# Stack copies moved from GpSimd's queue to SyncE's, and an earlier second weight load, in a post-norm attention + MoE block

## The chip, the cores and the metric

One Trainium2 chip, all 8 of its cores. The same program runs on each core: core 2b+h takes batch row b and half h of its tokens (512 query tokens, 1024 key tokens). Nothing is exchanged between cores. The metric is the device time of the slowest core in microseconds (us).

## The reference

Batch 4, 1024 tokens, width 256. First an attention layer, then a mixture-of-experts layer, each with a residual sum and a layer norm behind it:

```
qkv = x @ w_qkv.T + b_qkv                 # 16 heads of 16 features
scores = (q / 4) @ k.T + block_mask       # own block of 128, and global blocks 0
att = softmax(scores) @ v
x1 = layernorm(x + att @ w_out.T + b_out)
probs = softmax(x1 @ router_w + router_b); keep the top 8 of 64 experts, normalized
routed = sum_e gate_e * (silu(x1 @ w1_e + b1_e) @ w2_e + b2_e)   # hidden width 64
shared = sum over 2 experts, hidden width 512
out = layernorm(x1 + routed + shared)
```

Everything is float32; the kernel carries each operand as a float16 high part and a float16 low part and adds three products.

## The kernel before, in words

**Projections.** TensorE makes keys and queries for two "pairs" (0 and 1) of features and ScalarE (`qk_high`, line 462 and 466) and VectorE (`qk_low`, line 614 and 619) evict them from the accumulation memory as high and low parts: `kh`, `kl` for keys, `qmh`, `qml` (inside the tile `xk`) for queries.

**Stacks.** A score matmul contracts over a stack of 96 partitions: three copies of 32 (key high, key low, key high in `ks`; query high, high, low in `qz`), and two more partitions (`KROWS`, `KROWS`+1) that hold minus the row maximum. The copies are made by DMA, from on-chip memory to on-chip memory. The 16 heads are four "quads" (q = 0 to 3), each with two pairs. The copies are ordered in four groups (`STACK_GROUPS`): group 0 is quad 0 pair 0, group 1 quad 0 pair 1, group 2 quad 1 with both pairs, group 3 quads 2 and 3 with both pairs. A group has three key copies (`stack_keys`, line 339) and three query copies (`stack_queries`, line 348), of 64 KB each in groups 0 and 1, 128 KB in group 2, 256 KB in group 3. Group 0's keys and all queries are issued on SyncE's queue, the keys of groups 1 to 3 on GpSimd's.

**Ring.** For each quad TensorE first makes 12 score tiles whose maxima VectorE takes (`maxima`, lines 964 and 968; `maximum`, line 652), through a ring of three banks. The maxima of quads 0 and 1 (`MAX_LEAD` = 24) all stand ahead of the first scores. Two maxima into quad q+1, TensorE transposes quad q's maxima (`rows`, lines 976 and 978), VectorE turns them into two rows (`max_rows`, lines 660 to 665), and SyncE copies these into `qz` (line 373, two copies of 4 KB, tiles `braw` and `mrl`): "row q" from here on. The scores of quad q (`scores`, line 1011) wait for row q. Then ScalarE takes exponentials (line 493) and TensorE multiplies with the values (line 1022). Value projections (line 881 with `wah`, 16 half tiles) are put between the maxima of quads 0 and 1. SyncE issues in program order: the stacks, then row 0 to row 3. The first `normalize` of VectorE also waits until all stacks have landed, because it overwrites `kl`.

**Expert weights.** Ten groups of 1 MB (`w_ffn`) pass through two float32 buffers `graw0`, `graw1`. GpSimd loads and splits groups 0 to 5 into halves (`load_group`, line 400; `split_group`, lines 433 to 439) and issues the load of group g+2 once group g is split. From about 95 us on TensorE does the expert layer (line 881), 40 chunks, to the end.

Of the kernel before, what the change touches and what calls it, by code (L numbers as in the profile page):

```python
# [11 lines left out]
def post_ln_block_kernel(  # L12
# [139 lines left out]
    with ctx:  # L152
# [100 lines left out]
        s_high, s_low = sem("input_high_parts"), sem("input_low_parts")  # L253
        s_prj, s_vals = sem("projected"), sem("values_projected")
        s_qkh, s_qkl, s_v = sem("qk_high"), sem("qk_low"), sem("values_ready")
        STACK_LOADS = [6, 3, 3, 3]
        POOL_LOADS = [0, 3, 3, 3]
        s_stk = [sem(f"stacks_loaded{n}") for n in range(len(STACK_GROUPS))]
        s_key = [sem(f"keys_loaded{n}") for n in range(len(STACK_GROUPS))]
        s_row = [sem(f"max_rows_loaded{q}") for q in range(NQ)]  # L260
# [71 lines left out]
        def stack_keys(engine, group, signal):  # L332

            _, pairs = STACK_GROUPS[group]
            done = 3 * pairs[-1] + 1
            for part, places, ready in ((kh, (0, 2), s_qkh), (kl, (1,), s_qkl)):
                engine.wait_ge(ready, evicted[done])
                for to, rows, quads, pair in stack_rows(group, places):
                    engine.dma_start(ks[to, quads, pair, :], part[rows, pair, :]).then_inc(signal, 16)

        def stack_queries(engine, group, signal):

            _, pairs = STACK_GROUPS[group]
            done = 3 * pairs[-1] + 2
            for part, places, ready in ((qmh, (0, 1), s_qkh), (qml, (2,), s_qkl)):
                engine.wait_ge(ready, evicted[done])
                for to, rows, quads, pair in stack_rows(group, places):
                    engine.dma_start(qz[to, quads, pair, :, :], part[rows, pair, :, :]).then_inc(signal, 16)  # L348

        @block.sync  # L350
        def _(sp):
            for step, (is_weight, n) in enumerate(INPUT_SPLITS):
                if is_weight:
                    sp.dma_start(wa[:, :, W_COLS[n]], w_attn[:, :, W_COLS[n]]).then_inc(s_w[n], 16)
                else:
                    sp.dma_start(xk[:, :, X_HALF[n]], x_keys[:, :, X_HALF[n]]).then_inc(s_x[n], 16)
                if step == 1:
                    sp.wait_ge(s_bzero, 1)
                    for j in range(2):
                        sp.dma_start(braw[64 * j:64 * j + 2, :], bias_rows).then_inc(s_blo, 16)  # L360
            sp.dma_start(rwraw, router_w).then_inc(s_small, 16)
            sp.dma_start(b2raw, b2).then_inc(s_small, 16)
            sp.dma_start(bcol[:, :], hidden_bias).then_inc(s_small, 16)

            sp.wait_ge(s_pool, 2)
            stack_keys(sp, 0, s_stk[0])
            for group in range(len(STACK_GROUPS)):
                stack_queries(sp, group, s_stk[group])

            for q in range(NQ):  # L370
                sp.wait_ge(s_free, ring_index("rows", q) + 1)
                for j, part in enumerate((mrh, mrl[:, :])):
                    sp.dma_start(qz[KROWS + j:KROWS + j + 1, q, :, :, :], part).then_inc(s_row[q], 16)  # L373


            sp.wait_ge(s_gt32, 1)
            sp.dma_start(gate_rows, gate_t).then_inc(s_grow, 16)
            sp.wait_ge(s_grow, 16)
            sp.wait_ge(s_st, NSTEPS)
            for n in range(PE_GATES // 4, NR // 4):  # L380
                if n - PE_GATES // 4 == 4:
                    for g in range(POOL_GROUPS + 2, NG):
                        sp.wait_ge(s_wlow, NP * (g - POOL_GROUPS - 1))
                        sp.dma_start(graw[g % 2][:, :], w_ffn[g, :, :]).then_inc(s_late[g % 2], 16)
                if n - PE_GATES // 4 >= 4:
                    sp.wait_ge(s_hc, 4 * (n - 4) + 4)
                for a in range(2):
                    rows = gate_rows[8 * n + a:8 * n + 8:2, :]
                    sp.dma_start(spread[n % 4][HALF * a:HALF * a + HALF, :, :],
                                 rows.unsqueeze(0).to_broadcast([HALF, 4, Q])).then_inc(s_spread[n % 4], 16)  # L390

            for t in range(NT):
                sp.wait_ge(s_n2[t // 2], t % 2 + 1)
                sp.dma_start(out[:, t, :], y[:, t, :]).then_inc(s_out, 16)
            sp.wait_ge(s_out, NT * 16)

        @block.gpsimd
        def _(pool):
            def load_group(g):
                pool.dma_start(graw[g % 2][:, :], w_ffn[g, :, :]).then_inc(s_raw[g % 2], 16)  # L400

            def split_bias(cols, n):

                pool.tensor_scalar(braw[:, cols], braw[:, cols], SW, 1.0, ALU.mult, ALU.mult).then_inc(s_bstep, 1)
                pool.wait_ge(s_bstep, 3 * n + 1)
                pool.tensor_scalar(bpair[:, cols], braw[:, cols], 1.0, 1.0, ALU.mult, ALU.mult).then_inc(s_bstep, 1)
                pool.wait_ge(s_bstep, 3 * n + 2)
                pool.tensor_tensor(bpair[64:128, cols], braw[64:128, cols], bpair[64:128, cols], ALU.subtract)\
                    .then_inc(s_bstep, 1)
                pool.wait_ge(s_bstep, 3 * n + 3)  # L410


            pool.memset(ks[:, :, :, :].rearrange("p q c n -> p (q c n)").bitcast(f32), SROW_PAIR).then_inc(s_pool, 1)
            pool.wait_ge(s_pool, 1)
            pool.memset(qz[KROWS:128, :, :, :, :].rearrange("p q c e n -> p (q c e n)").bitcast(f32), 0.0)\
                .then_inc(s_pool, 1)
            pool.wait_ge(s_pool, 2)
            pool.wait_ge(s_blo, 2 * 16)
            split_bias(slice(0, B_OUT), 0)
            pool.wait_ge(s_x[1], 16)  # L420
            load_group(0)
            split_bias(slice(B_OUT, BW), 1)
            pool.memset(ident[:, :], 0.0).then_inc(s_pool, 1)
            pool.wait_ge(s_pool, 3)
            pool.affine_select(out=ident[:, :], in_=ident[:, :], compare_op=ALU.not_equal, fill=1.0,
                               base=0, pattern=[[-1, 128]], channel_multiplier=1).then_inc(s_pool, 1)

            def split_group(g):
                src, high, low = graw[g % 2], gh[:, g, :], gl[:, g, :]
                done = 3 * NP * g  # L430
                pool.wait_ge(s_raw[g % 2], 16 * (g // 2 + 1))
                for cols in W_PIECES:
                    pool.tensor_scalar(src[:, cols], src[:, cols], SW, 1.0, ALU.mult, ALU.mult).then_inc(s_split, 1)  # L433
                for n, cols in enumerate(W_PIECES):
                    pool.wait_ge(s_split, done + n + 1)
                    pool.tensor_scalar(high[:, cols], src[:, cols], 1.0, 1.0, ALU.mult, ALU.mult).then_inc(s_split, 1)  # L436
                for n, cols in enumerate(W_PIECES):
                    pool.wait_ge(s_split, done + NP + n + 1)
                    pool.tensor_tensor(low[:, cols], src[:, cols], high[:, cols], ALU.subtract).then_inc(s_split, 1)  # L439
                pool.wait_ge(s_split, done + 3 * NP)  # L440
                if g + 2 < NG:
                    load_group(g + 2)

            pool.wait_ge(s_pool, 4)
            for group in range(1, len(STACK_GROUPS)):
                stack_keys(pool, group, s_key[group])
            load_group(1)
            for g in range(POOL_GROUPS):
                split_group(g)

# [142 lines left out]
        def _(dve):  # L593
# [74 lines left out]
            def normalize(q, r):  # L668
                o = ps[:, ring_bank[r], :].rearrange("p (t g d) -> p t g d", t=NT, g=4)
                dve.wait_ge(s_ring, r + 1)  # L670
                if q == 0:
                    for n in range(len(STACK_GROUPS)):
                        if POOL_LOADS[n]:
                            dve.wait_ge(s_key[n], 16 * POOL_LOADS[n])
                    dve.wait_ge(s_stk[0], 16 * STACK_LOADS[0])
                dve.reciprocal(rc[q % 2][:, :, :], o[:, :, :, HD]).then_inc(s_rc, 1)
                dve.wait_ge(s_rc, q + 1)
                dve.tensor_tensor(att[:, :, 64 * q:64 * q + 64].rearrange("p t (g d) -> p t g d", g=4),
                                  o[:, :, :, 0:HD], rc[q % 2][:, :, :].unsqueeze(3).to_broadcast([128, NT, 4, HD]),
                                  ALU.mult).then_inc(s_free, 1)  # L680
# [622 lines left out]
```

## Time and profile before

| | |
|---|---|
| median of 3 runs | 213.65 us (212.29 to 213.69) |
| profiled execution, its own time | 211.48 us |
| its slowest core (core 5), span | 209.7 us |
| spans of the 8 cores | 205.4 to 209.7 us |
| TensorE busy | 177.5 us (85%) |
| VectorE, ScalarE, GpSimd busy | 121.1, 107.2, 79.2 us |
| chain that ended last | TensorE 68%, DMA 19%, VectorE 6% |

The chain of waits is followed back from the last instruction; a DMA's piece in it runs from issue to landing. The timeline gives each instruction's start, duration and, in brackets, how long its engine had idled and what ended that. Windows give busy time of each engine in a stretch, the granted TensorE clock as a share of 2.4 GHz, the busy share of the 16 DMA engines and what they moved.

### The profile page before, as it was taken

How to read it: one execution, taken by the hardware profiler on the slowest of the kernel's cores; microseconds unless marked ns; L12 is line 12 of the kernel's file. 1: busy time of each engine (PE TensorE's matmuls, PEld its weight loads, DVE VectorE, ACT ScalarE, POOL GpSimd, SP SyncE). 2: the span in 40 equal slices, each digit the busy share in tenths (PEclk: the TensorE clock that was granted, in tenths of full speed). 3: DMA queues.
4: the chain of work that ended last, by engine and by line, in shares of the span. 5: the costliest groups of instructions: out<-in, count | busy, mean ns of one | idle time of the engine just before them, and what ended most of it. 6: DMA issues, size and time to landing. Idle time of an engine off the chain costs nothing.

```text
span 209.7 us, 4151 instructions; the slowest of 8 cores (205.4 to 209.7 us)
## 1 busy us (share of the span) xinstructions
PE 177.5 (85%) x1684; PEld 118.3 (56%) x1684; DVE 121.1 (58%) x252; ACT 107.2 (51%) x165; POOL 79.2 (38%) x103
## 2 busy tenths in 40 slices
PE   0379955197998948998999999999999999999990
PEld 0025643073555534677767666666666666666680
DVE  5234876089879430166675327769778644444474
ACT  3245511006564825656995446766667544444452
POOL 8982699399999999940000000000000000000000
PEclk9999999679999996999999999999999999999999
DMA  5863499990605050504000399994763600000002
GB/s 146 174 229 135 105 183 213 213 254 4 206 0 205 0 206 2 202 17 186 3 0 0 47 227 210 210 232 131 248 131 71 129 0 3 0 0 3 0 0 100
DMA packets 9002, 23.21 MB, mean 111 GB/s; under 512 B 1348, under 2 KB 3140, under 8 KB 7704
## 3 DMA queue, kind: packets, MB, share of 16 engines
q1 hardware_dynamic: 7352, 13.19, 28.1%
q0 software_dynamic: 1632, 9.77, 15.4%
q8 instruction: 13, 0.21, 0.4%
q14 instruction: 5, 0.04, 0.1%
HBM read 19.11 MB, written 0.66 MB: 94 GB/s over the span
## 4 chain that ended last, share of the span: by engine, by line
PE 68%; DMA 19%; DVE 6%; SPq 2%; ACT 2%; issue 2%; DVEq 0%; ACTq 0%
PE ps L881 52%; DMA qz<-mrl 9%; DMA qz<-xk 6%; PE ps L891 5%; DMA xk<-x_keys 4%; PE ps L1011 3%; PE ps L1022 2%; SPq L348 1%; DVE mx L652 1%; PE ps L897 1%; PE ps L1161 1%; PE ps L964 1%; SPq L373 1%; DVE xk L619 1%; DVE ps L660 1%
## 5 line engine op out<-in xcount | busy, mean ns | idle before, releaser
L881 PE MATMUL ps<-gh,probs 128*128 128x256 f16 x320 | 54.4, 273 | 0.0
L881 PE MATMUL ps<-xh,gh 128*128 128x512 f16 (+1 forms) x172 | 47.8, 364 | 0.7 <-ACT xh L505 0.7
L537 ACT ACTIVATE wa<-ps,bcol 128x512 f32<-128x512 f32 x40 | 27.3, 686 | 34.1 <-PE ps L881 34.1
L881 PE MATMUL ps<-gl,probs 128*128 128x256 f16 x160 | 43.6, 273 | 0.0
L881 PEld LDWEIGHTS ps<-gh,probs 128*128 128x128 f16 x320 | 31.3, 98 | 11.3
L493 ACT ACTIVATE probs<-ps 128x1024 f32<-128x1024 f32 (+1 forms) x24 | 21.9, 952 | 15.5 <-PE ps L1011 15.5
L439 POOL TENSOR_TENSOR gl<-graw,gh 128x512 f16<-128x512 f32 x24 | 26.9, 1145 | 0.0
L652 DVE TENSOR_REDUCE mx<-ps 128x2 f32<-128x512 f32 x32 | 20.3, 679 | 10.3 <-PE ps L964 10.2
L881 PE MATMUL ps<-xh,gl 128*128 128x512 f16 (+1 forms) x86 | 24.3, 364 | 0.0
L881 PEld LDWEIGHTS ps<-xh,gh 128*128 128x128 f16 x172 | 16.6, 98 | 11.2 <-ACT xh L505 1.2
L767 DVE TENSOR_TENSOR probs<-xk,probs 128x512 f16<-128x512 f32 x32 | 21.9, 684 | 0.1
L548 ACT ACTIVATE probs<-xk 128x512 f16<-128x512 f32 x32 | 19.9, 623 | 3.2 <-DVE xk L762 3.2
L964 PE MATMUL ps<-ks,qz 128*128 128x256 f16 x64 | 11.9, 292 | 9.7 <-DMA qz<-xk 7.7
L762 DVE TENSOR_TENSOR xk<-wa,qz 128x512 f32<-128x512 f32 x16 | 11.1, 691 | 14.4 <-ACT wa L537 14.4
L1011 PE MATMUL ps<-qz,ks 128*128 128x64 f16 (+2 forms) x176 | 13.9, 226 | 5.0 <-DMA qz<-mrl 5.0
L881 PEld LDWEIGHTS ps<-gl,probs 128*128 128x128 f16 x160 | 15.7, 98 | 1.8
L433 POOL TENSOR_SCALAR graw<-graw 128x512 f32<-128x512 f32 x24 | 14.1, 618 | 3.5 <-DMA graw<-w_ffn 3.4
L436 POOL TENSOR_SCALAR gh<-graw 128x512 f16<-128x512 f32 x24 | 14.1, 607 | 0.0
L891 PE MATMUL ps<-xh,wah 128*128 128x512 f16 (+2 forms) x20 | 5.5, 371 | 10.0 <-ACT xh L456 10.0
L881 PEld LDWEIGHTS ps<-xh,gl 128*128 128x128 f16 x86 | 8.4, 98 | 8.9
L470 ACT ACTIVATE vs<-ps 128x512 f32<-128x512 f32 x4 | 2.4, 598 | 21.0 <-PE ps L881 21.0
L1011 PEld LDWEIGHTS ps<-qz,ks 128*128 128x128 f16 x176 | 8.6, 99 | 7.5 <-DMA qz<-mrl 5.9
(148 smaller groups left out, 258.3 us busy)
## 6 DMA issues: line engine op xcount, KB each, us to landing
graw<-w_ffn POOLq DMA_DIRECT2D x8, 1024.0 KB, 6.4
qz<-gate_rows SPq DMA_DIRECT2D x8, 512.0 KB, 7.4
ks<-gate_rows SPq DMA_DIRECT2D x4, 512.0 KB, 17.1
graw<-w_ffn SPq DMA_DIRECT2D x2, 1024.0 KB, 6.8
wa<-w_attn SPq DMA_DIRECT2D x4, 256.0 KB, 7.9
xk<-x_keys SPq DMA_DIRECT2D x2, 512.0 KB, 6.3
qz<-xk SPq DMA_DIRECT2D x3, 256.0 KB, 12.7
ks<-kh POOLq DMA_DIRECT2D x2, 256.0 KB, 7.2
```

The lines of the kernel that those rows point to most:

```text
L433: pool.tensor_scalar(src[:, cols], src[:, cols], SW, 1.0, ALU.mult, ALU.mult).then_inc(s_split, 1)
L436: pool.tensor_scalar(high[:, cols], src[:, cols], 1.0, 1.0, ALU.mult, ALU.mult).then_inc(s_split, 1)
L439: pool.tensor_tensor(low[:, cols], src[:, cols], high[:, cols], ALU.subtract).then_inc(s_split, 1)
L493: act.activation(probs[unit % 2][:, 2 * c:2 * c + 2, 0:w], ps[:, score_bank(n, 0):score_bank(n, 0) + 2, 0:w], ACT.Exp, scale=HD**-0.5 / SQ ...
L537: act.activation(hs[c % 4], ps[:, c % U_BANKS, :], ACT.Silu, bias=bcol[:, c:c + 1], scale=1.0 / (SX * SW)).then_inc(s_silu, 1)
L548: act.activation(hh[c % 4], hc[c % 4], ACT.Copy).then_inc(s_hh, 1)
L652: dve.reduce_max(dst, src, axis=AX.X).then_inc(s_free, 1)
L767: dve.tensor_tensor(hl[c % 4], hc[c % 4], hh[c % 4], ALU.subtract).then_inc(s_hl, 1)
L881: last = pe.matmul(dst, s, m, start=start and n == 0, stop=stop and n == len(terms) - 1, skip_group_check=skip)
L891: pe.matmul(ps[:, n, dst], (wah, wal)[a][:, k, col0:col0 + 128], (xh, xl)[b][:, k, tokens], start=start and a == b == k == 0, stop=False, ...
L964: last = pe.matmul(ps[:, bank, 256 * (t % 2):256 * (t % 2) + 256], qz[:, q, c, e, TB * t:TB * t + TB], keys, start=True, stop=True)
L1011: last = pe.matmul(ps[:, score_bank(n, e), dst:dst + w], ks[:, q, c, TB * i:TB * i + TB], qz[:, q, c, e, src:src + w], start=True, stop=True)
```

## The change

Three edits. The three key copies of group 3 leave GpSimd's queue and are issued on SyncE, behind group 2's queries and ahead of group 3's own queries, on the group's other semaphore (`s_stk[3]`, now six copies). The load of weight group 1, which stood behind all key copies on GpSimd, is issued right behind that of group 0. The waits are adapted to it: `maxima` of quad 2 needs six copies on `s_stk[3]`, and the first `normalize` waits for groups 0 and 3 on `s_stk`, for groups 1 and 2 on `s_key`.

```diff
-        STACK_LOADS = [6, 3, 3, 3]
-        POOL_LOADS = [0, 3, 3, 3]
+        STACK_LOADS = [6, 3, 3, 6]
+        POOL_LOADS = [0, 3, 3, 0]
...
             stack_keys(sp, 0, s_stk[0])
             for group in range(len(STACK_GROUPS)):
+                if group == len(STACK_GROUPS) - 1:
+                    stack_keys(sp, group, s_stk[group])
                 stack_queries(sp, group, s_stk[group])
...
             pool.wait_ge(s_x[1], 16)
-            load_group(0)
+            for g in range(2):
+                load_group(g)
             split_bias(slice(B_OUT, BW), 1)
...
             pool.wait_ge(s_pool, 4)
-            for group in range(1, len(STACK_GROUPS)):
+            for group in range(1, len(STACK_GROUPS) - 1):
                 stack_keys(pool, group, s_key[group])
-            load_group(1)
             for g in range(POOL_GROUPS):
                 split_group(g)
...
                     for n in range(len(STACK_GROUPS)):
                         if POOL_LOADS[n]:
                             dve.wait_ge(s_key[n], 16 * POOL_LOADS[n])
-                    dve.wait_ge(s_stk[0], 16 * STACK_LOADS[0])
+                        else:
+                            dve.wait_ge(s_stk[n], 16 * STACK_LOADS[n])
```

On SyncE, from the first stack copies to row 0; `ks<-kh` and `ks<-kl` are key copies, `qz<-xk` query copies, `qz<-braw` and `qz<-mrl` the two halves of a row. Before:

```order
L339 DMA ks<-kh 32x1024 x2
L339 DMA ks<-kl 32x1024
L348 DMA qz<-xk 32x1024 x6
L348 DMA qz<-xk 32x2048 x3
L348 DMA qz<-xk 32x2x2048 x3
L373 DMA qz<-braw 1x16x128
L373 DMA qz<-mrl 1x16x128
```

And with the change:

```order
L339 DMA ks<-kh 32x1024 x2
L339 DMA ks<-kl 32x1024
L348 DMA qz<-xk 32x1024 x6
L348 DMA qz<-xk 32x2048 x3
L339 DMA ks<-kh 32x2x2048 x2
L339 DMA ks<-kl 32x2x2048
L348 DMA qz<-xk 32x2x2048 x3
L375 DMA qz<-braw 1x16x128
L375 DMA qz<-mrl 1x16x128
```

The three key copies of group 3 (32x2x2048) now stand between group 2's queries and everything behind them, row 0 among it.

On GpSimd, from the first weight load to the second group's split. Before:

```order
L400 DMA graw<-w_ffn 128x2048
L404 TENSOR_SCALAR braw<-braw 128x576
L425 AFFINE_SELECT ident<-ident 128x128
L339 DMA ks<-kh 32x1024 x2
L339 DMA ks<-kl 32x1024
L339 DMA ks<-kh 32x2048 x2
L339 DMA ks<-kl 32x2048
L339 DMA ks<-kh 32x2x2048 x2
L339 DMA ks<-kl 32x2x2048
L400 DMA graw<-w_ffn 128x2048
L433 TENSOR_SCALAR graw<-graw 128x512 x4
```

And with the change:

```order
L402 DMA graw<-w_ffn 128x2048 x2
L406 TENSOR_SCALAR braw<-braw 128x576
L428 AFFINE_SELECT ident<-ident 128x128
L339 DMA ks<-kh 32x1024 x2
L339 DMA ks<-kl 32x1024
L339 DMA ks<-kh 32x2048 x2
L339 DMA ks<-kl 32x2048
L436 TENSOR_SCALAR graw<-graw 128x512 x4
L439 TENSOR_SCALAR gh<-graw 128x512 x4
```

Four DMA issues that stood between group 2's keys and the first split are gone from there: three moved to SyncE, one to the front.

## Rows read from the trace of the kernel before

**Rows 1.** Chain of waits, core 5: start us, duration us, what.

```profile
28.39 12.81 DMA qz<-xk
73.65 5.79 DMA qz<-mrl
```

**Rows 2.** Timeline of TensorE: start, us, line, form, [idle before <- releaser].

```profile
24.50 0.60 PE L964 MATMUL ps<-ks,qz 128*128 128x256 f16 x4
31.09 0.61 PE L964 MATMUL ps<-ks,qz 128*128 128x256 f16 x4 [0.77 <-DMA qz<-xk]
41.24 1.03 PE L964 MATMUL ps<-ks,qz 128*128 128x256 f16 x4 [6.94 <-DMA qz<-xk]
49.37 0.60 PE L1011 MATMUL ps<-qz,ks 128*128 128x512 f16 x2 [0.36 <-DMA qz<-mrl]
79.48 1.89 PE L1011 MATMUL ps<-qz,ks 128*128 128x512 f16 x4 [3.57 <-DMA qz<-mrl]
```

**Rows 3.** DMA issues on core 5, from narrow windows: count, KB each, us to landing.

```profile
qz<-xk SPq DMA_DIRECT2D x1, 64.0 KB, 2.0
ks<-kh POOLq DMA_DIRECT2D x1, 128.0 KB, 3.7
graw<-w_ffn POOLq DMA_DIRECT2D x1, 1024.0 KB, 13.9
qz<-xk SPq DMA_DIRECT2D x2, 256.0 KB, 13.0
graw<-w_ffn POOLq DMA_DIRECT2D x1, 1024.0 KB, 10.4
graw<-w_ffn POOLq DMA_DIRECT2D x1, 1024.0 KB, 7.8
```

**Rows 4.** Windows, core 5: engines' busy us, then clock, DMA share, GB/s.

```profile
24.00:48.00 24.00, 14.04 (x143) 9.97 (x140) 14.62 (x30) 2.98 (x6) 20.31 (x31) 0.86 0.95 203
26.00:34.00 8.00, 5.48 (x65) 3.95 (x66) 6.61 (x14) 0.60 (x1) 7.97 (x14) 1.00 1.04 186
41.20:45.70 4.50, 4.46 (x31) 3.28 (x32) 3.22 (x7) 0.00 (x0) 3.99 (x7) 0.59 1.03 189
64.00:68.00 4.00, 3.46 (x76) 2.64 (x72) 3.54 (x8) 1.59 (x2) 4.00 (x7) 1.00 0.71 262
79.00:82.50 3.50, 3.02 (x44) 1.55 (x44) 0.00 (x0) 1.94 (x2) 3.17 (x5) 0.51 0.00 0
```

**Rows 5.** Timeline of VectorE: first maxima of quads 0 and 1, last of quad 0.

```profile
26.76 2.48 DVE L652 TENSOR_REDUCE mx<-ps 128x2 f32<-128x512 f32 x4
33.92 1.01 DVE L652 TENSOR_REDUCE gx<-ps 128x1 f32<-128x384 f32 x2
43.70 0.35 DVE L660 TENSOR_REDUCE ps<-ps 16x64 f32<-16x192 f32 x1 [0.53 <-PE ps L978]
```

**Rows 6.** Timeline of GpSimd and its DMA issues.

```profile
12.27 0.73 POOL L400 DMA_DIRECT2D graw<-w_ffn  x1 [0.31 <-POOL bpair L408]
...
22.80 1.13 POOL L339 DMA_DIRECT2D ks<-kh  x2 [5.73 <-ACT kh L462]
...
26.07 1.12 POOL L339 DMA_DIRECT2D ks<-kh  x2
...
27.72 0.57 POOL L400 DMA_DIRECT2D graw<-w_ffn  x1
37.74 0.61 POOL L400 DMA_DIRECT2D graw<-w_ffn  x1 [0.30 <-POOL gl L439]
41.71 2.35 POOL L433 TENSOR_SCALAR graw<-graw 128x512 f32<-128x512 f32 x4 [3.36 <-DMA graw<-w_ffn]
71.26 0.57 POOL L400 DMA_DIRECT2D graw<-w_ffn  x1 [0.30 <-POOL gl L439]
```

**Rows 7.** SyncE's issues: the twelve stack queries, and row 0.

```profile
19.86 13.28 SPq L348 DMA_DIRECT2D qz<-xk  x12
45.33 0.57 SPq L373 DMA_DIRECT2D qz<-mrl  x1
```

## The prediction

> **What bounds the kernel now.** I read the table of spans first: 205.4 to 209.7 us, so core 5 is read below. Then the chain of waits: from about 88 us to the end it is TensorE work with little else, so the change can act only on the attention part, and the rest moves along. Ahead of that two DMA pieces stand out: a query stack of 12.81 us (28.39 to 41.20) and row 3 of 5.79 us (73.65 to 79.44) [rows 1]. The timeline of TensorE says what they hold up: quad 1's first maxima wait 6.94 us for the stack, quad 0's scores 0.36 us for row 0, quad 3's scores 3.57 us for row 3 [rows 2]. The DMA issues say why a 128 KB copy takes 12.81 us: one of 64 KB landed in 2.0 us at 20 us, one of 128 KB in 3.7 us at 24 us, but behind group 2's queries in time came group 3's keys and a weight load, which itself took 13.9 us [rows 3]. The windows: from 24 to 48 us the DMA engines are busy for 0.95 of the time at 203 GB/s, 4.87 MB in all [rows 4]. The bound is a full DMA system, in which what is needed at 34 us shares with what is needed much later.
>
> **A price for DMA work.** One weight load alone, 64 to 68 us, is 4 x 262 GB/s = 1.05 MB and 4 x 0.71 = 2.84 us of all engines' time [rows 4]. The stretch 24 to 48 us holds 22.8 us of engine time; less two weight loads (5.7 us) 17.1 us are left for 4.87 - 2.10 = 2.77 MB, which is what groups 1 to 3 come to (2688 KB). So copies between on-chip tiles cost 6.2 us per MB: groups 1 and 2 (1152 KB, 1.18 MB) 7.3 us, group 3 (1536 KB, 1.57 MB) 9.7 us.
>
> **Part 1: quad 1's stacks.** Group 3's keys and the weight load no longer run beside group 2. From 24.4 us groups 1 and 2 need 7.3 us of engine time: 31.7 us. The other limit is the last issue: the twelve query issues took 13.28 us, 1.1 each against 0.57 for one without a jam [rows 7], so group 2's last goes out at about 28.2 instead of 30.4 us and with 3.7 us to landing [rows 3] is there at 31.9 us. TensorE wants it at 41.24 - 6.94 = 34.3 us, or at 33.5 us if the 0.77 us before quad 0's second half [rows 2] go too. Both waits go: **the first stall vanishes.**
>
> What is late next? First VectorE. It ends quad 0's maxima at 34.93 us, less 0.77 = 34.2 us, and needs for quad 1 what it needed before: from 41.89 us, 0.65 us behind TensorE's 41.24 us, to the scores at 49.37 us are 7.5 us, of which 0.53 us were waiting [rows 5]. So 34.2 + 7.0 = 41.2 us is the earliest for quad 0's scores: 8.2 us gained at most.
>
> Second, row 0. It is ready to be issued at about 34.2 + 1.3 (two maxima) + 1.0 (the row) + 0.6 = 37.1 us. On SyncE's queue it stands behind group 3, now 1536 KB instead of 768 KB. Group 3's six copies begin to be served when groups 1 and 2 are done, 31.7 us, and take 9.7 us: 41.4 us. Weight load 2, issued on GpSimd at 37.74 us before [rows 6], comes at 35.5 us (part 2); if its 2.84 us are served ahead of row 0 too, that is 44.3 us. The ends are 41.4 and 44.3 us. I take the upper one, since the nearest rows speak for service in about the order of arrival: weight load 2 landed at 37.74 + 10.4 = 48.1 us, after group 3's queries (at most 32.6 + 13.0 = 45.6 us) that were issued before it, and row 0, issued later, at 49.33 us, after both [rows 2, 3, 6]. So scores of quad 0 at 44.4 instead of 49.37 us: **5.0 us gained.** TensorE then idles some 3 us; after such an idle time its clock was at 0.51 of 2.4 GHz from 79 to 82.5 us, and four matmuls took 1.89 us where two take 0.60 us [rows 2, 4]. That is up to 1.5 us; I put it at zero since row 3's wait behind it takes it up, and keep 1.5 us for the range.
>
> The Trainium skill (DMA: Bandwidth & Descriptors, Rules for kernel authors) says that spreading DMAs over issuing engines does not help bandwidth, as all run on the same 16 engines; this speaks against moving the keys. The trace agrees as to the total: 186 GB/s with both queues at work (26 to 34 us) and 189 GB/s with SyncE's carrying most (41.2 to 45.7 us) [rows 4]. Taken as all there is to it, the rule gives rival 2.
>
> **Part 2: GpSimd.** Three key issues (26.07 to 27.72 us, 1.65 us) and the load's issue (0.57 us) leave the place ahead of the first split, and the wait of 3.36 us for weight group 1 goes, since it is loaded at about 13 us and needed at 36 us [rows 6]. So all later loads come 2.2 us (load 2), then 5.6 us earlier (loads 3 to 7). The front issue delays the bias split and the identity by 0.6 us; GpSimd then waited until 22.80 us for keys, so this is covered, and would cost 0.6 us if not.
>
> Row 3 depends on that. Weight load 6 is issued at 71.26 us and takes 7.8 us, landing at 79.06 us; row 3, issued 2.4 us behind it, lands at 79.44 us, 0.4 us after [rows 1, 3, 6]. With load 6 at 65.7 us and row 3 issued at 73.65 - 5.0 = 68.65 us, row 3 is still behind it and lands at about 73.8 us: 5.6 us earlier. TensorE is ready for it at 75.9 - 5.0 = 70.9 us, so row 3's landing decides. From there on all is TensorE's: **5.6 us is the sum**, row 0's 5.0 plus 0.6 out of row 3's wait.
>
> **Costs put at zero.** Weight load 1 at 13 us shares with group 0: that group's queries go out by 21.8 us and landed in 2.0 us; TensorE takes them at 24.50 us, and VectorE is not free before 26.76 us [rows 2, 3, 5]. Two megabytes from 12.3 us need 5.7 us of engine time, so they are through by about 21 us. Each us that group 0 lands behind 26.3 us would cost one. The first normalize now waits for group 3 on SyncE's queue, landed by 44.3 us and asked for at about 60 us. The expert layer asks for weight groups no earlier relative to GpSimd than before: both move by 5.6 us.
>
> **Sum.** The profiled execution had a span of 209.7 us and a time of 211.48 us; 5.6 us less gives 204.1 and 205.9 us. The median of the runs is 213.65 us, 2.2 us above the profiled one, so I forecast 213.65 - 5.6 = **208.0 us**. I read core 5 alone; that the other seven, whose spans lie within 4.3 us below it, gain about as much is assumed.
>
> **Rivals.**
> 1. *Row 0 and row 3 go ahead of the weight loads.* Row 0 then lands at 41.4 us and 8.0 us are gained there. Row 3 is issued at 65.65 us, just ahead of load 6 at 65.7 us, and no longer waits for it: up to 3.5 us more, and the slow clock's 1.5 us at most. 8 to 12 us gained, 201.6 to 205.6 us. For it: the margin is small, and the row copies are 4 KB. Against: rows 0 and 3 both landed just behind a weight load. 0.25.
> 2. *Order and queue count for nothing.* Everything in flight shares the engines, group 3's keys take as much from group 2 on SyncE's queue as on GpSimd's, and only the weight load's 2.84 us are gone from the jam: quad 1 starts at 41.24 - 2.84 = 38.4 us, 2.8 us are gained, 210.8 us. This is where the Trainium skill's rule above would leave it. Against: 768 KB of group 3's queries, issued behind group 2's on the same queue, had to wait until group 2 was through. 0.11.
> 3. *Slower: SyncE's queue is a narrow one.* All 1536 KB of group 3 now pass ahead of row 0 on one queue. From 28.4 to 41.2 us this queue brought in only group 2's and some of group 1's queries, under 0.58 MB in 12.8 us, 45 GB/s. If that is its own limit, group 3 takes 35 us from 31.7 us and row 0 lands at 66.7 us: 17 us slower, 231 us. It decides from 1.57 MB / (49.3 - 31.7) = 89 GB/s downward. Against: from 41.2 to 45.6 us the same queue brought 768 KB of group 3's queries, 0.79 MB in 4.4 us or 179 GB/s, out of 189 GB/s in all [rows 4]. 0.03.
> 4. *No effect*, because another piece (group 1, SyncE's issuing, the other cores) fills the gap: within 2 us of 213.65. 0.05.
>
> The forecast, 4.3 to 7 us gained (206.7 to 209.4 us), keeps 0.56. **Range** 203.0 to 211.0 us: the forecast, rival 2 and half of rival 1 hold 0.8. A measurement tells about 1%, 2.1 us, from no change: faster 0.56 + 0.25 + 0.1 = 0.91, same 0.05, slower 0.04.
>
> **What will show it.** TensorE's wait ahead of quad 1's maxima is under 1 us (else part 1 is wrong, and rival 2 gives 4 us). Quad 0's scores start at 44.4 us after a wait of about 3 us for row 0 (at 41.2 us without one under rival 1). GpSimd's second split starts at 36 us without a wait, load 6 is issued near 65.7 us and row 3 lands 0.4 us after load 6. Quad 0's first maxima stay at 24.5 us. The forecast is wrong if group 0 lands late, if row 0's place in time is other than that of the weight load ahead of it, or if row 3 escapes.

## The result: slower, and the profile after

| | before | after |
|---|---|---|
| median of 4 runs each, same chip | 213.16 us (212.29 to 213.69) | 216.38 us (215.77 to 216.51) |
| profiled execution, its own time | 211.48 us | 215.77 us |
| slowest core, span | core 5, 209.7 us | core 1, 214.0 us |
| span of core 5 | 209.7 us | 210.1 us |
| spans of the 8 cores | 205.4 to 209.7 us | 205.0 to 214.0 us |

The ratio is 1.0179, 95% interval 1.0133 to 1.0225: the kernel is 1.8% slower, where 208.0 us and a gain of 5.6 us had been forecast. The range (203.0 to 211.0 us) does not hold the result either. In this document ratios leave out executions in the slower state (one die at a lower clock, or over 1.5% above the fastest execution of the same kernel), which medians include.

The page of the profile after, slowest core: where the chain before held 6% of VectorE, this one holds 12%, and the chain by line has an entry that is new, a single instruction of VectorE (`DVE braw L628`).

```profile
PE ps L884 52%; DMA qz<-mrl 8%; PE ps L1014 5%; DVE braw L628 4%; PE ps L1025 3%; DMA braw<-bias_rows 3%; DVE mx L654 3%; PE ps L894 3%; PE ps L967 2%; PE ps L971 1%; POOL bpair L410 1%; PE ps L1164 1%; POOL bpair L408 1%; PE ps L900 1%; DVE xk L621 1%
```

Line 628 is the scaling of `b2` to its float16 high part, one of four small VectorE operations (`small_halves`: the high and low parts of the router's weights and of `b2`). The timeline of VectorE on core 1, after (start, duration, engine and line, operation):

```profile
24.60 0.33 DVE L626 TENSOR_SCALAR rwh<-probs 128x128 f16<-128x128 f32 x1
24.83 9.39 DVE L628 TENSOR_SCALAR braw<-probs 128x256 f16<-128x256 f32 x1
34.26 0.29 DVE L630 SCALAR_TENSOR_TENSOR rwl<-probs,rwh 128x128 f16<-128x128 f32 x1
34.80 2.48 DVE L654 TENSOR_REDUCE mx<-ps 128x2 f32<-128x512 f32 x4
```

The same instruction in the trace of before, core 5, took 0.28 us, and quad 0's maxima followed at 26.76 us [rows 5]. The second row is GpSimd's first split on the same core:

```profile
25.89 0.28 DVE L626 TENSOR_SCALAR braw<-probs 128x256 f16<-128x256 f32 x1
...
28.31 2.36 POOL L433 TENSOR_SCALAR graw<-graw 128x512 f32<-128x512 f32 x4
```

What stands beside it is on GpSimd. Its timeline on core 1, after:

```profile
24.93 2.36 POOL L436 TENSOR_SCALAR graw<-graw 128x512 f32<-128x512 f32 x4
27.26 2.35 POOL L439 TENSOR_SCALAR gh<-graw 128x512 f16<-128x512 f32 x4
29.59 4.48 POOL L442 TENSOR_TENSOR gl<-graw,gh 128x512 f16<-128x512 f32 x4
34.37 0.61 POOL L402 DMA_DIRECT2D graw<-w_ffn  x1 [0.30 <-POOL gl L442]
```

The long instruction starts 0.1 us ahead of the split of weight group 0 and ends at 34.22 us, with the split's twelfth instruction (34.07 us). So it is on all eight cores: 9.38 to 9.42 us each. In the trace of before the scaling started 2.4 us ahead of the split on every core (core 5: 25.89 against 28.31 us), and GpSimd was issuing DMAs meanwhile [rows 6].

TensorE then waits for VectorE. Its waits on core 1, after:

```profile
29.23 1.01 PE L967 MATMUL ps<-ks,qz 128*128 128x256 f16 x4 [5.73 <-issue]
35.54 0.61 PE L967 MATMUL ps<-ks,qz 128*128 128x256 f16 x2 [4.12 <-DVE mx L654]
52.45 0.60 PE L1014 MATMUL ps<-qz,ks 128*128 128x512 f16 x2 [2.28 <-DMA qz<-mrl]
83.61 1.13 PE L1014 MATMUL ps<-qz,ks 128*128 128x512 f16 x4 [3.51 <-DMA qz<-mrl]
```

On core 5:

```profile
35.13 0.61 PE L967 MATMUL ps<-ks,qz 128*128 128x256 f16 x2 [7.97 <-DVE mx L654]
50.78 0.60 PE L1014 MATMUL ps<-qz,ks 128*128 128x512 f16 x2 [1.54 <-DMA qz<-mrl]
```

TensorE waits 7.97 us for VectorE, and the piece at 35.13 us had started at 27.50 us before (7.6 us late); quad 1's maxima at 42.04 us against 41.24 us, with no wait for a stack on any core; quad 0's scores at 50.78 against 49.37 us; row 3's at 79.85 against 79.48 us [rows 2]. The 6.94 us stall went as forecast, and a hold of 9.4 us that stands ahead of it ate it.

The slowest core lost more. Core 1 before:

```profile
22.14 0.60 PE L964 MATMUL ps<-ks,qz 128*128 128x256 f16 x4
47.46 0.60 PE L1011 MATMUL ps<-qz,ks 128*128 128x512 f16 x2 [0.19 <-DMA qz<-mrl]
75.28 1.89 PE L1011 MATMUL ps<-qz,ks 128*128 128x512 f16 x4 [2.42 <-DMA qz<-mrl]
```

Quad 0's scores start at 52.45 instead of 47.46 us, quad 3's at 83.61 instead of 75.28 us, and the span is 214.0 instead of 205.6 us: 5.0, 8.3 and 8.4 us late. Of the 3.3 us between the first two, 2.3 us are waits (for row 2 1.16 us, where there was none; for row 3 3.51 us, where it was 2.42 us). The other 1.0 us goes with a stretch at 1.2 GHz: at 54 to 56 us, behind the wait for row 0, the granted clock was 0.50, where it was 1.00 before. Quad 0's first maxima start at 29.23 us instead of 22.14 us, since their stack came late; that is a second cost, taken up below. The clock was at 0.50 behind that idle time too, from 28 to 40 us, but before it had been at 0.50 from 34 to 44 us, behind the wait for quad 1's stacks. The windows of core 1, after (columns as in [rows 4]):

```profile
24.00:28.00 4.00, 0.00 (x0) 0.00 (x0) 4.00 (x4) 0.14 (x1) 3.97 (x8) 0.80 1.04 238
28.00:32.00 4.00, 2.19 (x13) 1.47 (x13) 4.00 (x1) 0.00 (x0) 4.00 (x6) 0.50 1.05 207
36.00:40.00 4.00, 4.00 (x34) 3.18 (x33) 2.30 (x5) 0.60 (x1) 4.00 (x8) 0.50 1.06 147
54.00:56.00 2.00, 2.00 (x18) 1.57 (x15) 1.88 (x6) 1.05 (x3) 2.00 (x3) 0.50 0.00 0
```

The cores differ. Core 0 has the hold as well and ends 3.3 us earlier than before (205.0 against 208.3 us). On cores 0 and 4 row 3's last copy was issued ahead of the next weight load (73.61 against 76.04 us, 76.26 against 76.96 us) and TensorE did not wait for it; on the other six it was issued 0.7 to 2.1 us behind that load and TensorE waited 2.3 to 3.5 us.

### The profile page after: what moved, and what is told of

The parts are those of the page before. It is cut to its first block, busy times and chain, and to the rows that moved or that the text cites. A ratio compares the mean times of both kernels' runs of the same rounds, so it can differ in the third digit from the quotient of the medians.

```text
span 214.0 us, 4151 instructions; the slowest of 8 cores (205.0 to 214.0 us)
## 1 busy us (share of the span) xinstructions
PE 178.5 (83%) x1684; PEld 119.6 (56%) x1684; DVE 132.7 (62%) x252; ACT 107.3 (50%) x165; POOL 78.3 (37%) x100
## 4 chain that ended last, share of the span: by engine, by line
PE 69%; DVE 12%; DMA 11%; POOL 2%; ACT 2%; issue 1%; SPq 1%; DVEq 0%; ACTq 0%; POOLq 0%
PE ps L884 52%; DMA qz<-mrl 8%; PE ps L1014 5%; DVE braw L628 4%; PE ps L1025 3%; DMA braw<-bias_rows 3%; DVE mx L654 3%; PE ps L894 3%; PE ps L967 2%; PE ps L971 1%; POOL bpair L410 1%; PE ps L1164 1%; POOL bpair L408 1%; PE ps L900 1%; DVE xk L621 1%
## 5 line engine op out<-in xcount | busy, mean ns | idle before, releaser
L967 PE MATMUL ps<-ks,qz 128*128 128x256 f16 x64 | 12.9, 304 | 10.3 <-issue 5.7
L1014 PE MATMUL ps<-qz,ks 128*128 128x64 f16 (+2 forms) x176 | 14.5, 235 | 7.0 <-DMA qz<-mrl 7.0
L1014 PEld LDWEIGHTS ps<-qz,ks 128*128 128x128 f16 x176 | 9.8, 106 | 9.5 <-DMA qz<-mrl 7.7
L967 PEld LDWEIGHTS ps<-ks,qz 128*128 128x128 f16 x64 | 5.2, 106 | 14.5 <-issue 6.5
```

The source lines that it names most:

```text
L967: last = pe.matmul(ps[:, bank, 256 * (t % 2):256 * (t % 2) + 256], qz[:, q, c, e, TB * t:TB * t + TB], keys, start=True, stop=True)
L1014: last = pe.matmul(ps[:, score_bank(n, e), dst:dst + w], ks[:, q, c, TB * i:TB * i + TB], qz[:, q, c, e, src:src + w], start=True, stop=True)
```

## The experiments

**Theory A**: GpSimd's split of group 0 holds a VectorE instruction that runs beside it; the change started the split earlier and let the two meet. Rivals: the long instruction is harmless and the loss lies elsewhere (group 0's late stack, the DMA jam), or moving those four operations gains by itself, whatever the change does. In the expectations quoted below A is the hold throughout; each names its own rivals.

| run | times (median, us) | ratio to before, 95% interval |
|---|---|---|
| e1 after, four operations earlier | 206.25 | 0.9722 [0.9672, 0.9772] |
| e2 after, GpSimd waits for them | 207.09 | 0.9750 [0.9693, 0.9807] |
| e3 before, four operations earlier | 211.31 | 0.9975 [0.9938, 1.0013] |
| e4 before, with the hold | 212.05 | 0.9995 [0.9956, 1.0035] |
| e5 e3 with load 1 early | 207.80 | 0.9806 [0.9748, 0.9863] |
| e6 e3 with the keys moved | 209.11 | 0.9847 [0.9765, 0.9928] |
| e7 after, entry in the middle of the split | 215.85 | 1.0207 [1.0127, 1.0287] |
| e8 e1, loads held behind rows | 211.84 | 0.9728 [0.9655, 0.9801] |
| e9 e1, loads 2 and 5 in mid-split | 209.50 | 0.9762 [0.9671, 0.9854] |
| e10 e1 again | 206.04 | 0.9722 [0.9678, 0.9766] |
| e11 e9, last split behind the norm | 203.18 | 0.9610 [0.9550, 0.9670] |
| e12 e9, last split behind the pick | 204.24 | 0.9672 [0.9612, 0.9732] |

### e1 and e2: keep the two apart

e1 moves the four operations ahead of the sixth eviction, so that they are through before GpSimd starts:

```
             for n in range(6):
+                if n == 5:
+                    small_halves()
                 qk_low(n)
...
-            small_halves()
```

> The changed kernel with VectorE's four small instructions on the router and b2 weights moved ahead of its last query eviction, so that they run while GpSimd issues DMAs and not while it splits. Theory A (VectorE's float32 to float16 scaling of b2 is held until GpSimd's split of weight group 0 is over): the scaling takes 0.3 us instead of 9.4, quad 0's first maxima come at 25 to 26 us instead of 34 to 35, the change's own effect shows at last, and the time is about 207.5 us (205 to 209.5) beside 213.2 before. Theory B (the time goes into the full DMA system: late stacks and late row 0): the scaling is short too, but the time stays within 1% of the changed kernel's 216.4.

e2 leaves VectorE alone and lets GpSimd wait instead:

```
+            pool.wait_ge(s_init, SETUP_DVE + 4)
             for g in range(POOL_GROUPS):
                 split_group(g)
```

> The changed kernel, in which GpSimd waits for the same four VectorE instructions before it starts to split weight group 0, nothing else moved. Theory A: the split starts at about 25.8 us instead of 24.9, the scaling takes 0.3 us, the time is that of the kernel with the four instructions moved forward, plus at most 1 us (206 to 210.5). Theory B: within 1% of 216.4.

Measured: 206.25 and 207.09 us. One edit of each engine's program, neither taking any work away, turns the 1.8% loss into a gain of 2.8 and 2.5%. The timeline of VectorE in e1, core 7, and the waits of TensorE there:

```profile
23.13 0.29 DVE L628 TENSOR_SCALAR braw<-probs 128x256 f16<-128x256 f32 x1
...
25.32 2.47 DVE L655 TENSOR_REDUCE mx<-ps 128x2 f32<-128x512 f32 x4
```

```profile
30.53 0.61 PE L968 MATMUL ps<-ks,qz 128*128 128x256 f16 x4 [1.65 <-DMA qz<-xk]
46.47 1.03 PE L1015 MATMUL ps<-qz,ks 128*128 128x512 f16 x2 [5.69 <-DMA qz<-mrl]
```

No wait stands ahead of quad 1, and quad 0's scores wait for row 0 until 46.47 us. Row 0 comes in together with weight load 2, for which GpSimd's third split waits (timeline of GpSimd, same core; the first row is the load's issue):

```profile
34.94 0.61 POOL L402 DMA_DIRECT2D graw<-w_ffn  x1 [0.30 <-POOL gl L442]
...
46.33 2.35 POOL L436 TENSOR_SCALAR graw<-graw 128x512 f32<-128x512 f32 x4 [0.72 <-DMA graw<-w_ffn]
```

In e2 GpSimd waited 0.86 us for VectorE and the scaling took 0.29 us (core 5, VectorE and GpSimd):

```profile
23.45 0.29 DVE L629 TENSOR_SCALAR braw<-probs 128x256 f16<-128x256 f32 x1
24.50 2.35 POOL L436 TENSOR_SCALAR graw<-graw 128x512 f32<-128x512 f32 x4 [0.86 <-DVE braw L633]
```

The rest is as in e1. Without the hold there is no loss, shown from both sides. The stacks and loads are issued as in the changed kernel, so the jam is not what made the instruction long.

### e3 and e4: the same two things in the kernel before

> Control: the kernel before with the same four VectorE instructions moved ahead of the last query eviction. Both theories: they were not held there (0.3 us each), the stall for quad 1's stacks stays at 6 to 10 us, so the time is 213.2 within 0.7%.

> The kernel before, in which VectorE waits for the first instruction of GpSimd's split of group 0 (at about 28.9 us) ahead of its scaling of b2; DMA order untouched. Theory A: the scaling is held until that split is over, at 37.5 us, 8.5 us or so in all, quad 0's maxima start at about 38.2 us, quad 0's scores at 52 to 53 us instead of 49.4, and the time is 215 to 218.5 us although no DMA has moved. Theory B: the scaling takes 0.3 us after the wait, quad 0's maxima start at 29.8 us and hide in the stall for quad 1's stacks: time 213.2 within 1%.

e3 makes the same move in the kernel before: 0.9975, no difference. The four operations are worth nothing by themselves. e4 makes the `b2` scaling of the kernel before meet the split:

```
                 dve.tensor_scalar(rwh[:, :, :], rwraw, SW, None, ALU.mult).then_inc(s_init, 1)
+                dve.wait_ge(s_split, 1)
                 dve.tensor_scalar(b2h, b2raw, SW, None, ALU.mult).then_inc(s_init, 1)
```

The timeline of VectorE, core 6, and of GpSimd beside it:

```profile
27.85 4.18 DVE L627 TENSOR_SCALAR braw<-probs 128x256 f16<-128x256 f32 x1 [3.07 <-POOL graw L433]
32.06 1.12 DVE L629 SCALAR_TENSOR_TENSOR rwl<-probs,rwh 128x128 f16<-128x128 f32 x1
```

```profile
27.11 2.36 POOL L433 TENSOR_SCALAR graw<-graw 128x512 f32<-128x512 f32 x4
29.43 2.35 POOL L436 TENSOR_SCALAR gh<-graw 128x512 f16<-128x512 f32 x4
31.76 4.83 POOL L439 TENSOR_TENSOR gl<-graw,gh 128x512 f16<-128x512 f32 x4
```

The hold appears in the old kernel too, but for 4.17 or 4.18 us on all eight cores and not until the end of the split, and the time stays the same. Of theory A the mechanism stands and the size failed. The delay of about 9 us (3.1 waiting, 4.2 held, 1.7 for the two operations behind) disappears in the old stall for quad 1's stacks, which lasts till about 41 us anyway: the jam that the change removes was also the slack in which a hold cost nothing. The scores of core 5 in e4:

```profile
49.78 0.60 PE L1012 MATMUL ps<-qz,ks 128*128 128x512 f16 x2
```

e4 also says what the hold alone does not explain. Its maxima start at 34.34 us on core 5, those of the changed kernel at 34.39 us, and yet e4 has 212.05 us and the changed kernel 216.38 us. So the hold takes the gain away, and the loss on top of it goes with what comes behind it. In the changed kernel weight load 3 goes out at 43.8 to 45.1 us, 1.4 to 2.4 us ahead of row 0's last copy on every core, and TensorE waits 1.5 to 2.9 us for row 0 on all eight. In e4 load 3 goes out at 49.0 to 53.6 us, 3.8 us or more behind row 0, and only core 4 waits for that row, 0.74 us. No run takes this part of the loss by itself.

### e7: does the moment of entry set the length?

The same added wait in the changed kernel.

> The changed kernel, in which VectorE waits for the first instruction of GpSimd's split of group 0 ahead of its scaling of b2 (the small instructions at their old place). The same wait in the kernel before gave a hold of 4.2 us instead of 9.4. Theory A1 (the scaling is held as long as GpSimd works without a gap, whenever it asks): it ends with the split at 34.2 us again and the time is 216.4 within 1%. Theory A2 (it is held until GpSimd's scalar instructions are through, 4.7 us into the split, when it asks in their midst): it ends at about 29.5 us, the two-input instructions behind it take 1.1 and 1.4 us, quad 0's maxima start at about 32 us instead of 34.5, and the time is 212 to 215 us.

Timeline of VectorE, core 0:

```profile
24.33 8.55 DVE L629 TENSOR_SCALAR braw<-probs 128x256 f16<-128x256 f32 x1 [0.75 <-POOL graw L436]
```

Entered 0.75 us into the split, it is held to the split's end, 8.54 or 8.55 us on all eight cores, and the time is that of the change (215.85 us). So it is not the entry ahead of GpSimd that makes 9.4 us out of 4.2. What lets it go with the split's eighth instruction in e4, where it was entered at the same point, and only with its twelfth here stays open.

### e5 and e6: the parts of the change without the hold

e5 is e3 with load 1 early, and group 3's keys still on GpSimd:

```
-            load_group(0)
+            for g in range(2):
+                load_group(g)
...
-            load_group(1)
```

e6 is e1 with these lines undone: the keys on SyncE, load 1 in its old place.

> One half of the change alone: the kernel before with the small VectorE instructions moved forward and weight load 1 issued right behind load 0; group 3's keys stay on GpSimd's queue, 768 KB issued beside group 2. Theory A (transfers are served in about the order of arrival): the 2.8 us of load 1 are gone from ahead of quad 1's stacks, group 3's keys are not, so the stall ahead of quad 1 is 3 to 4.5 us instead of 6 to 10 and the time 208.5 to 210.5 us beside 212.2 before. Theory B (the keys' move carries nothing, the load does all): the stall is under 1 us and the time within 0.7% of the 206.3 us of both halves together.

> The other half alone: small VectorE instructions forward, group 3's keys on SyncE behind group 2's queries, weight load 1 at its old place behind GpSimd's keys of group 2 (at about 25.5 us, so ahead of group 2's queries). Theory A: quad 1's stacks wait for load 1 too, 2.8 us of it, so a stall of 1 to 3 us is left, and row 0 lands 2 to 3 us later than with both halves (46.5 us), at 48 to 50 us: time 208 to 211 us. Theory B: the load was the whole stall, so 6 us or more are left and the time is 212.2 within 0.7%.

e5 gains 1.7 points against e3, e6 1.3, both together (e1) 2.5. In e5 TensorE still waits for quad 1's stacks on all eight cores, 0.7 to 4.5 us (3 to 4.5 us expected); on core 5 quad 1's first maxima start at 39.56 us (2.51 us waited), at 40.32 us in e3 and, without a wait, at 32.91 us in e1. In e6 that wait was 0.3 to 6.6 us on six cores (1 to 3 us expected), and quad 0's second half waited 2.4 to 5.5 us for its stack on five. So neither part takes the stalls away alone. In time, the intervals of e5 and e1 (0.8 points apart) overlap. e5 came in below what theory A had allowed (208.5 to 210.5 us), and the hold cannot be the reason, as it is absent. The loads' earlier places (GpSimd no longer waits for group 1) may be worth more than I had put down; no run tests that.

The two runs also show the price of load 1. Quad 0's first maxima, which wait for group 0's stack, start at 22.0 to 25.1 us in e6, as in before (22.1 to 24.5 us), and at 22.8 to 29.6 us in e5, where load 1 runs beside that stack. In the changed kernel it goes, in the main, by when GpSimd issues the two loads, behind its split of the bias rows:

| core (after) | 4 | 0 | 5 | 3 | 7 | 1 | 6 | 2 |
|---|---|---|---|---|---|---|---|---|
| loads 0 and 1 issued, us | 11.80 | 12.25 | 12.35 | 14.42 | 14.44 | 15.05 | 15.07 | 15.64 |
| quad 0's first maxima, us | 23.09 | 22.71 | 25.96 | 26.74 | 25.97 | 29.23 | 28.95 | 30.48 |

Group 0's three query copies took 3.0 and 3.5 us to landing on cores 0 and 4, 7.3 to 7.6 us on cores 1, 6 and 2. On core 0 before, the one load went out at 16.07 us and the maxima still started at 24.36 us. So two loads that go out 3 us later put the first maxima off by up to 7 us. In the changed kernel the hold covers this, since VectorE is held until 34 us in any case; in e1 row 0's landing covers it (core 0: first maxima at 29.01 us, then a wait of 1.89 us for row 0). What it costs in time no run separates.

### e8, e9, e10: is row 0 late because of weight load 2?

e8 adds `if g < NQ: pool.wait_ge(s_row[g], 2 * 16)` ahead of `load_group(g + 2)`: that load goes out only once row g has landed. e9 puts loads 2 and 5 into the middle of the split ahead, behind rows 0 and 3, and leaves the rest. e10 is e1 again, beside e9. The edit of e9:

```
+            LATE_LOADS = {1: 0, 4: 3}
...
+                if g in LATE_LOADS:                       # ahead of the third step of split g
+                    pool.wait_ge(s_row[LATE_LOADS[g]], 2 * 16)
+                    load_group(g + 1)
...
-                if g + 2 < NG:
+                if g + 2 < NG and g + 1 not in LATE_LOADS:
```

> The changed kernel with the small VectorE instructions forward, and weight loads 2 to 5 each issued by GpSimd only when row 0 to row 3 has landed. Theory A (a row lands behind the weight load that was issued ahead of it): row 0 lands at 41 to 43.5 us instead of 46.4, right behind group 3, rows 1 to 3 land within 3 us of their issue, quad 0's scores start 3 to 5 us earlier, and the time is 201.5 to 204 us beside 206.3. Theory B (row 0 is late because it stands behind group 3's 1536 KB in SyncE's queue, the load beside it costs nothing): row 0 stays at 45 us or later and the time at 206.3 within 0.7%.

> Built on the version with the two scalings early (206.25 us), where row 0 landed together with weight load 2 at 43 to 46.7 us and TensorE waited 1.9 to 6.6 us for it. Here GpSimd issues load 2 not ahead of its split of group 1 but in the middle of it, and only once row 0 has landed; load 5 likewise in the middle of the split of group 4, once row 3 has landed. The splits themselves keep their times. Theory A (service in about the order of arrival: row 0 waits for the megabyte of load 2 in front of it): row 0 lands 2.8 us or more earlier, quad 0's scores start at 41 to 43 us, load 2 lands by about 46 us so that GpSimd's third split stays at 46 to 47 us, VectorE's layer norm is not held, and the time falls by 2 to 4 us against the same version without the edit: 202 to 204 us. Rival R (row 0 waits for group 3's stacks alone, load 2 costs it nothing): scores of quad 0 stay at 43 to 46.7 us, the time stays at 205.5 to 207 us. Rival S (GpSimd is held by its wait for row 0, its splits move back and meet VectorE's layer norm): row 0 early, but the time is 208 us or more and a one-column operation of VectorE takes over 3 us near 88 us.

> The changed kernel with the two small scalings moved ahead, a second time, as the base for the run beside it. Both theories: 205.5 to 207 us, quad 0's scores after a wait of 2 to 6.6 us for row 0.

The mechanism was as theory A had it: row 0 lands at 41.9 to 43.7 us on the five cores of e9 that wait for it (43.0 to 46.7 us in e1). In e8 quad 0's scores started at 40.3 to 45.3 us, on four of the cores without a wait for row 0. The time was not: five executions of e9 took 205.6 to 211.9 us, five of e10 205.9 to 206.1 us. In e8 three of five lay at 211.8 to 213.4 us and two at about 206 us. The trace of e9 says why. Timelines of VectorE and GpSimd, core 6 (its span is 207.7 us, the longest):

```profile
81.95 7.23 DVE L742 SCALAR_TENSOR_TENSOR nmr<-mv,rstd 128x1 f32<-128x1 f32 x1
```

```profile
80.03 2.36 POOL L438 TENSOR_SCALAR graw<-graw 128x512 f32<-128x512 f32 x4
82.36 2.35 POOL L441 TENSOR_SCALAR gh<-graw 128x512 f16<-128x512 f32 x4
84.69 4.47 POOL L447 TENSOR_TENSOR gl<-graw,gh 128x512 f16<-128x512 f32 x4
```

and core 1 in the same execution:

```profile
81.86 0.37 DVE L742 SCALAR_TENSOR_TENSOR nmr<-mv,rstd 128x1 f32<-128x1 f32 x1
...
84.59 1.10 DVE L742 SCALAR_TENSOR_TENSOR nmr<-mv,rstd 128x1 f32<-128x1 f32 x1
```

An operation on one column, 0.16 us elsewhere, took 0.2 to 7.2 us in the layer norm. With attention 4 us earlier, the norm meets GpSimd's split of group 5. Each hold ends where a GpSimd instruction ends (core 1 at 82.2 and 85.7 us, core 6 with the split at 89.16 us), but with which one differs from core to core. In e8 cores 4 and 6 were held 4.95 us in the same place. In e10, where the norm comes behind the split on every core, it is 0.16 us on all of them; core 0:

```profile
87.05 0.16 DVE L737 SCALAR_TENSOR_TENSOR nmr<-mv,rstd 128x1 f32<-128x1 f32 x1
```

### e11 and e12: take the second meeting away

```
             for g in range(POOL_GROUPS):
+                if g == POOL_GROUPS - 1:
+                    pool.wait_ge(s_y2, 2)         # e12: s_pick, 1
                 split_group(g)
```

> The run before this one (loads 2 and 5 in the middle of a split, behind rows 0 and 3) brought row 0 in at 42 to 43.7 us, as theory A had it, but its times lay between 205.6 and 211.9 us, and in its trace a one-column operation of VectorE's layer norm, of 0.16 us elsewhere, took 1.0 to 7.2 us beside GpSimd's split of group 5. Here GpSimd starts that split only when both odd tiles of the layer norm are normalized, about 85 us. Theory A (the same hold as the scaling of b2 met, in a second place, is all that ate the gain): the one-column operations take 0.16 us on every core, the time falls to 200 to 203.5 us and its scatter to about 1 us, unless a later operation of VectorE meets the split instead (then 203 to 206 us, with that operation over 1 us). Rival T (the scatter has another cause, the clock or the die): one-column operations short, but times still spread over 205 to 212 us. Rival U (GpSimd's split of group 5 comes too late for the expert layer): a wait of TensorE for gl or for a weight load after 95 us, 206 us or more.

> As the run beside it, but the split of group 5 starts only when VectorE has built the first pick as well, about 90 us, so that the two-input operations at 86 to 90 us (the lower half of the normalized tokens, the selector) run with GpSimd idle; those of the first experts' chunks then run beside it. Theory A: one-column operations 0.16 us, the selector 0.17 us, 200 to 204 us; held operations, if any, are the low halves of the first chunks at 91 to 100 us. Rival T: times spread over 205 to 212 us. Rival U: TensorE waits for weights after 95 us, 206 us or more.

Timelines of VectorE, of GpSimd and of TensorE in e11, core 0:

```profile
83.87 0.16 DVE L744 SCALAR_TENSOR_TENSOR nmr<-mv,rstd 128x1 f32<-128x1 f32 x1
```

```profile
87.11 2.35 POOL L438 TENSOR_SCALAR graw<-graw 128x512 f32<-128x512 f32 x4 [7.41 <-DVE probs L746]
89.43 2.79 POOL L441 TENSOR_SCALAR gh<-graw 128x512 f16<-128x512 f32 x4
92.19 6.01 POOL L447 TENSOR_TENSOR gl<-graw,gh 128x512 f16<-128x512 f32 x4
```

```profile
42.77 1.03 PE L1022 MATMUL ps<-qz,ks 128*128 128x512 f16 x2 [5.17 <-DMA qz<-mrl]
```

The one-column operation takes 0.16 us on all eight cores, the executions lie at 201.95 to 204.71 us (a scatter of 2.8 us, where about 1 us was expected), and the median of 203.18 us is 3.9% below the kernel before. GpSimd idles 5 to 8 us and then pays too: its third step takes 6.01 instead of 4.48 us beside VectorE's later operations, at a place where nobody waits for it. e12 puts the split behind those operations too. It meets the next ones (its three steps take 2.79, 3.39 and 4.87 us on core 0), and is no better (204.24 us, where 200 to 204 us was expected). e11 is the version that beats both kernels.

## Why the prediction was wrong, point by point

**Part 1, quad 1's stacks: right in its mechanism.** No core waits for them any more, and e5 and e6 show that both edits are needed for it. The shorter wait, 0.77 us for quad 0's second half, was to go too and stayed in e1: 0.98 us on core 5, 0.9 and 1.7 us on cores 1 and 7. Rival 2 (order and queue count for nothing) falls: load 1 alone left the stall, and the keys' move alone gained 1.3 points.

**Part 1, row 0: right in order, 2 us short in size.** The price was 44.3 us with load 2 ahead, 41.4 us without. Core 5 of e1 had 46.67 us, and cores 0, 1 and 5 to 7 landed at 45.9 to 46.7 us. Without load 2 (e9, e11) row 0 lands at 41.0 to 43.7 us. So "service in about the order of arrival" holds there, and row 0's upper value was the right end to take. On cores 2 to 4 of e1 it was 43.0 to 44.9 us. The 2 us on core 5 fit the price of a copy: in 32 to 40 us e1 moves 139 to 147 GB/s on core 5 with the DMA engines full, 6.8 to 7.2 us per MB where 6.2 had been used; for the 2.75 MB of groups 1 to 3 that is 1.7 to 2.8 us. No run tests this.

**Part 2, GpSimd's earlier place: the step that failed.** "Three key issues and the load's issue leave the place ahead of the first split" was costed at a gain only. What was never asked is what runs on VectorE beside the split, once it is earlier. The four operations were in the trace of before, at 25.76 to 26.8 us, right ahead of the maxima of [rows 5], and the first split stood behind the load's issue of 27.72 us [rows 6]. With the forecast's own 2.2 us the split comes to 26.1 us, 0.2 us behind the start of the `b2` scaling; measured, it came to 24.53 us, since the keys were ready earlier too. The price is 9.4 us at the one engine that TensorE waits for next, and behind it row 0 comes after weight load 3 instead of ahead of it (e4). Even the hold itself had a trace: core 4 of before has a one-column operation of the layer norm at 0.98 instead of 0.16 us, with GpSimd in its last split.

The Trainium skill (SBUF — State Buffer, Who interferes with whom) says that VectorE and GpSimd share one pair of ports as an exclusive lock, and that a VectorE `tensor_scalar` can enter a two-port mode and then blocks against GpSimd; an operation with two inputs in SBUF blocks against a GpSimd operation that reads SBUF; reductions never do. The trace agrees as to who is held: the `tensor_scalar` for 9.39 us, the one-column operation with two inputs for up to 7.23 us, and four maxima take 2.47 us beside a split (e1) as they took 2.48 us mostly without one [rows 5].

By the same section whichever starts first has the pair for that instruction, and the other waits until it ends. Behind the hold of e4 that fits: the two operations with two inputs took 1.12 and 1.37 instead of 0.29 and 0.42 us, about one GpSimd subtraction each (1.2 us). But the changed kernel's scaling was recorded 0.1 us ahead of the split and twelve of GpSimd's passed in a row; the measurement decides.

**Costs put at zero, weight load 1: failed on half of the cores.** The limit, 26.3 us for group 0's landing, was stated; cores 1, 2, 3 and 6 pass it (26.7 to 30.5 us). It was worked out from core 5, where the loads go out at 12.3 us, and assumed for the rest. The three cores that pass it most (1, 2 and 6) have the three longest spans, 212.7 to 214.0 us, but no run shows what the late stack adds to the time beside the hold.

**Part 2, row 3: right place, other reason.** What the prediction calls load 6 is the sixth, weight group 5's (71.26 us before). It is issued at 66.44 us in e1 on core 5 (forecast 65.7 us), but row 3 at 71.17 us, 4.7 us behind it, and lands 2.5 us later at 73.65 us (forecast 73.8 us): on a free DMA system. The match of the numbers is luck, since row 0 came 2.3 us later than forecast. In the changed kernel row 3, issued at 75.25 us, stands behind the next load (74.28 us), and the wait stayed at 2.3 to 3.5 us on six cores. On cores 0 and 4, where it goes out ahead of the load, rival 1's condition holds for row 3 and the wait is gone; row 0 went ahead of its load on no core.

**The sum.** Without the hold (e1) the change gains 5.9 us against the 5.6 us forecast, but in other shares: on core 5 2.7 us by quad 0's scores (forecast 5.0) and 3.1 us more by quad 3's (forecast 0.6). With it, it loses 3.2 us. None of the four rivals had this, the slower one least: SyncE's queue is not narrow. The hold was one term, left out, larger than each of the others.

## What to carry to other kernels

An edit that moves one engine earlier changes what it runs beside; for VectorE and GpSimd list, at the new time, which instructions of the two overlap, and look at the margins (here 2.4 us) before calling the move free. A small instruction whose duration differs from core to core, or a time that scatters where the trace has no other cause, can point to such a meeting; moving the short side ahead, or letting the engine with slack wait, cost under 1 us here. A stall that goes was also the cover of what stood beside it: read the slowest core's own path, not one core's for eight.

## What the runs showed of the hardware

- A VectorE `tensor_scalar` of 0.28 us, float32 to float16, is held by a run of GpSimd instructions on on-chip tiles beyond the one that it meets: 9.4 us and, entered in mid-run, 8.5 us to the twelfth and last, 4.2 us to the eighth, in three programs, each the same to 0.04 us on all eight cores.
- A one-column operation with two on-chip inputs is held likewise, to the end of GpSimd's next instruction or of a later one, differing from core to core of one execution: 0.2 to 7.2 us.
- GpSimd pays in turn where VectorE's two-input operations are many: 6.01 instead of 4.48 us for four subtractions (e11).
- Beside a 384 KB stack, two weight loads (2 MB) issued at 15.0 to 15.6 us went with 7.3 to 7.6 us to landing for its three query copies (median of each core); issued at 11.8 and 12.25 us, with 3.5 and 3.0 us.
- A 4 KB copy issued 2.2 us behind a 1 MB weight load, with the DMA engines full, landed with that load (46.47 against 46.33 us on core 7 of e1); a row issued ahead of the load was not waited for (row 3 on cores 0 and 4 of the changed kernel).
